# Key/query tile ahead of the transposes of the probabilities in a fused two-layer cross-attention kernel

**Trace summary.** One profiled execution on the slowest core, in us unless ns is written; L12 is line 12 of the kernel. 1 busy time (PEld: TensorE's weight loads), 2 busy tenths in 40 slices (PEclk: granted clock), 3 DMA queues, 4 the chain that ended last, 5 costly groups with the idle time before them and its releaser, 6 DMA issues.

```text
span 850.4 us, 18223 instructions
## 1 busy us (share of the span) xinstructions
PE 812.4 (96%) x6128; PEld 727.0 (85%) x6128; DVE 598.8 (70%) x1169; ACT 534.3 (63%) x1235; POOL 375.0 (44%) x607
## 2 busy tenths in 40 slices
PE   5788988899999999999999999999999999999998
PEld 5567877688899999999999898999999999998898
DVE  5877766566776777676776878776776767778754
ACT  4556465645776667667676777767676666667631
POOL 3443312745454445335436654543454444436520
PEclk9999999999999999999999999999999999999999
DMA  5520000100010101001030100110020001001000
GB/s 174 200 77 25 2 2 14 50 25 1 14 50 14 39 13 52 25 12 40 21 111 15 51 25 14 39 50 27 13 59 17 25 12 49 26 14 43 8 26 25
DMA packets 18073, 31.89 MB, mean 38 GB/s; under 512 B 2513, under 2 KB 6098, under 8 KB 17746
## 3 DMA queue, kind: packets, MB, share of 16 engines
q1 hardware_dynamic: 17138, 26.77, 10.2%
q10 hardware_dynamic: 864, 4.19, 1.3%
HBM read 29.91 MB, written 1.05 MB: 36 GB/s over the span
## 4 chain that ended last, share of the span: by engine, by line
PE 82%; DVE 9%; ACT 4%; issue 3%; POOL 1%; DMA 0%; ACTq 0%; DVEq 0%; POOLq 0%
PE ps_proj L1498 17%; PE ps_proj L1499 16%; PE ps_proj L1500 16%; PE ps_trans L1523 6%; PE ps_score L1498 4%; PE ps_score L1500 4%; PE ps_score L1499 4%; PE ps_ctx L1498 3%; PE ps_ctx L1499 3%; PE ps_ctx L1500 3%; DVE shift L1176 3%; PE ps_score L1611 1%; PE ps_score L1623 1%; ACT e L799 1%; PE ps_ctx L1645 1%
## 5 line engine op out<-in xcount | busy, mean ns | idle before, releaser
L558 POOL TENSOR_SCALAR probs<-probs,rden 128x257 f32<-128x257 f32 x256 | 120.7, 486 | 301.0 <-DVE rden L1075 300.1
L963 ACT ACTIVATE pt_hi<-ps_trans 128x512 fp32r<-128x512 f32 x128 | 76.7, 599 | 72.2 <-PE ps_trans L1523 71.7
L743 ACT ACTIVATE probs<-ps_score,nmax 128x257 f32<-128x257 f32 x256 | 118.4, 472 | 1.3 <-issue 0.8
L1436 DVE TENSOR_TENSOR pt_lo<-ps_trans,pt_hi 128x512 fp32r<-128x512 f32 x128 | 88.2, 689 | 28.9 <-ACT pt_hi L963 27.7
L529 POOL TENSOR_TENSOR w_lo<-w_raw,w_hi 128x512 fp32r<-128x512 f32 x72 | 97.3, 1359 | 19.0 <-ACT w_hi L704 19.0
L1262 DVE SCALAR_TENSOR_TENSOR kt_lo<-ps_proj,cols,kt_hi 128x512 fp32r<-128x512 f32 x64 | 48.0, 751 | 57.2 <-ACT kt_hi L839 57.2
L1069 DVE TENSOR_REDUCE nmax<-ps_score 128x2 f32<-128x514 f32 x128 | 86.7, 678 | 0.0
L1262 DVE SCALAR_TENSOR_TENSOR qt_lo<-ps_proj,cols,qt_hi 128x512 fp32r<-128x512 f32 x64 | 48.1, 751 | 53.4 <-ACT qt_hi L839 53.3
L1498 PE MATMUL ps_proj<-ht_hi,w_lo 128*128 128x512 f32 (+1 forms) x192 | 79.7, 415 | 1.7 <-DVE ht_lo L1131 1.1
L839 ACT ACTIVATE kt_hi<-ps_proj,cols 128x512 fp32r<-128x512 f32 x64 | 44.2, 690 | 56.6 <-PE ps_proj L1500 53.6
L839 ACT ACTIVATE qt_hi<-ps_proj,cols 128x512 fp32r<-128x512 f32 x64 | 44.1, 690 | 54.8 <-PE ps_proj L1500 45.4
(11 more groups left out here) (197 smaller groups left out, 2558.2 us busy)
## 6 DMA issues: line engine op xcount, KB each, us to landing
w_raw<-in_weights SPq DMA_DIRECT2D x86, 256.0 KB, 2.7
x_sb<-in_x SPq DMA_DIRECT2D x4, 256.0 KB, 3.1
ct_raw<-in_ctxt SPq DMA_DIRECT2D x4, 256.0 KB, 3.6
vrow<-in_vrows ACTq DMA_DIRECT2D x1, 1024.0 KB, 4.7
vtmp<-in_vrows ACTq DMA_DIRECT2D x1, 1024.0 KB, 7.7
vrow<-in_vrows ACTq DMA_DIRECT2D x1, 768.0 KB, 3.7
xn<-in_vrows ACTq DMA_DIRECT2D x1, 768.0 KB, 5.8
rows<-in_rows SPq DMA_DIRECT2D x1, 640.0 KB, 5.6
```

Source lines behind the costliest of these rows:

```text
L558: last = nc.gpsimd.tensor_scalar(e, e, rden[:, slot, c:c + 1], 1.0, ALU.mult, ALU.mult)
L743: last = nc.scalar.activation(probs[:, slot, c, 0:KEYS1], score_banks(n, KEYS1)[:, c, :], ACT.Exp, bias=nmax[:, slot, c:c + 1], accum_out= ...
L963: nc.scalar.activation(pt_hi[:, n % 2, :], ps_trans[:, :], ACT.Copy).then_inc(A1.pt_hi, 1)
L1436: nc.vector.tensor_tensor(pt_lo[:, n % 2, :], ps_trans[:, :], pt_hi[:, n % 2, :].bitcast(f32), ALU.subtract).then_inc(A1.pt_lo, 1)
```

**Timings so far.**

| | value |
|---|---|
| median of 3 runs | 849.87 us (848.05 to 852.08) |
| profiled execution, its own time | 852.22 us |
| its span | 850.4 us |
| PE busy | 812.4 us (96%) |
| PEld busy | 727.0 us (85%) |
| DVE busy | 598.8 us (70%) |
| ACT busy | 534.3 us (63%) |
| POOL busy | 375.0 us (44%) |
| PE's share of the chain that ended last | 82% |
| mean granted TensorE clock | 0.996 |

**Computes.**

```python
def _cross_attention(q_in, kv_in, wq, bq, wk, bk, wv, bv, wo, bo, bias_k, bias_v):
    qh = (q_in @ wq + bq).reshape(b, q_len, H, K)          # H = 16, K = 128
    kh = (kv_in @ wk + bk).reshape(b, t, H, K)
    vh = (kv_in @ wv + bv).reshape(b, t, H, K)
    kh = jnp.concatenate([kh, broadcast(bias_k)], axis=1)  # 257 keys
    vh = jnp.concatenate([vh, broadcast(bias_v)], axis=1)
    weights = softmax(einsum('bqhk,bthk->bhqt', qh, kh) / sqrt(K))
    ctx = einsum('bhqt,bthk->bqhk', weights, vh).reshape(b, q_len, H * K)
    return ctx @ wo + bo

x = x + _cross_attention(layer_norm(x), ctx_2048, ...)     # twice
x = x + gelu(layer_norm(x) @ w_fc1 + b_fc1) @ w_fc2 + b_fc2
```

**Change tried.** In a step that turns no norm batch and has a key/query tile, TensorE does that tile ahead of the transposes. ScalarE takes the tile's high part ahead of the high part of the turned probabilities, and VectorE does the same with the low parts. The steps that turn a batch keep their order. No work is added or taken away.

```diff
 # ScalarE
+            def probs_hi(it, n):
+
+                act.wait_ge(A1.turned, it * ITEMS + (n + 1 + SEED))
+                nc.scalar.activation(pt_hi[:, n % 2, :], ps_trans[:, :], ACT.Copy).then_inc(A1.pt_hi, 1)
...
-                    act.wait_ge(A1.turned, it * ITEMS + (n + 1 + SEED))
-                    nc.scalar.activation(pt_hi[:, n % 2, :], ps_trans[:, :], ACT.Copy).then_inc(A1.pt_hi, 1)
                     turning = b_turned is not None and which != "last"
                     if turning:
+                        probs_hi(it, n)
                         context_hi1(it, which, n - 1)
                     if has_kq(which, n):
...
                         kq_hi_of(w, j, h, kq_bias(w, which, it, n), kq_bank())
+                    if not turning:
+                        probs_hi(it, n)
 # VectorE
+            def probs_lo(it, n):
+
+                dve.wait_ge(A1.pt_hi, it * ITEMS + (n + 1 + SEED))
+                nc.vector.tensor_tensor(pt_lo[:, n % 2, :], ps_trans[:, :], pt_hi[:, n % 2, :].bitcast(f32),
+                                        ALU.subtract).then_inc(A1.pt_lo, 1)
...
-                    dve.wait_ge(A1.pt_hi, it * ITEMS + (n + 1 + SEED))
-                    nc.vector.tensor_tensor(pt_lo[:, n % 2, :], ps_trans[:, :], pt_hi[:, n % 2, :].bitcast(f32),
-                                            ALU.subtract).then_inc(A1.pt_lo, 1)
...
                     if turning:
+                        probs_lo(it, n)
                         context_lo1(it, which, n - 1)
...
                         kq_lo_of(w, j, h, kq_bias(w, which, it, n), kq_bank())
+                    if not turning:
+                        probs_lo(it, n)
 # TensorE
                     if turning:
                         batch_turned(n)
-                    transposes(it, n)
-                    if turning:
+                        transposes(it, n)
                         context(it, n - 1)
                     if has_kq(which, n):
                         kq_tile(n)
+                    if not turning:
+                        transposes(it, n)
```

**After the run.** New time over old: 0.9978, so close to no change.

| | before | after |
|---|---|---|
| median of 20 runs | 849.56 us | 847.86 us |
| ratio (95% interval) | | 0.9978 (0.9968 to 0.9988) |
| profiled execution: span | 850.4 us | 845.4 us |
| first to last score block of the long rounds | 596.03 us | 593.88 us |

A forecast was written before the change was run, and what follows sets the result against it. TensorE was taken to bound the long rounds. From 849.9 us, 1.3 us of shorter waits came off and 0.8 us of new waits went on, giving 849.4 us, range 847 to 852.5, no change that can be told.

The forecast's parts named there:

- Waits where TensorE stood: TensorE, long rounds: earlier low parts take most waits not behind norm-batch turns and most of 0.5 us before L1850; 1 to 1.5 us.
- The plain steps: Query tile's low part in a plain step: ends 0.17 us before the scores that may read it; would come about 0.4 us sooner.
- The steps behind the turning pairs: First plain step behind a turning pair: tile waits for ht_lo, 0.2 to 0.3 us at three places, under 1 us together.
- The parts of the probabilities: They come about 2 us later at no cost: the context reading them is a step (4.7 us) away.
- The strongest way to slower: VectorE steps with statistics, norm batch or odd value tile: later pt_lo, cx_lo queue ahead; TensorE waits 0.3 us in about 15.

**Why the prediction was right about the range and mis-sized the gain.**

The forecast was 849.4 us, no change that can be told, from 1.3 us gained and 0.8 us lost. Measured were 847.86 us against 849.56 us, ratio 0.9978 (0.9968 to 0.9988): inside the range, and a small gain that can be told. The stretch between the first and the last score block of the long rounds lost 2.15 us where the sum had 0.5 us; the range of 847 to 852.5 us was wide beside the 1.7 us that the sum had not in it.

**The main cause.** TensorE waited less for the low parts of the key and query tiles, which are ready earlier (2.0 us); its own new order of matmuls made other gaps shorter (1.1 to 1.4 us); new waits behind the norm batches took 1.25 us back. The two attentions of the second layer run as eight long rounds of 16 steps. In a step TensorE does scores, four transposes of the probabilities, a key or query tile, context, and a value or output tile. Between the first and the last score block of these rounds the time fell from 596.03 to 593.88 us, by 2.15 us. It is a sum of gains and one loss:

| what | us |
|---|---|
| waits of TensorE for the low part of a key or query tile, at three places | -1.60 |
| step 0 of the first round, whose transposes no longer stand ahead of its tile | -0.08 |
| the scores of all other steps, which wait less for the query's low part | -0.44 |
| all other matmuls of these steps | -1.28 |
| a new wait for the low part of the normalised input, at three places | +1.25 |

A difference of 0.01 us to the numbers elsewhere is rounding.

The first and the third line, 2.04 us together, are low parts that are ready earlier: with the tile and its two parts ahead of the transposes and the parts of the probabilities, the query's low part ends 4.01 us behind the start of its step's scores instead of 4.45. With TensorE's new order kept and only ScalarE's and VectorE's put back it ended at 4.79, and the same stretch took 612.21 us and the kernel 868.13 us. The second line and 1.06 of the 1.28 us of the fourth are there in that kernel too, where the low parts are late, so they come with TensorE's order and not with the low parts. Why the fourth is there is open.

**Waits where TensorE stood, forecast as 1 to 1.5 us back.** About right: 0.43 us in the first two steps of the first round, 0.62 us ahead of the turn in step 11 of the round that ends the first attention, 0.63 us ahead of the scores in the last round, together 1.68 us. Of the first, 0.08 us is the step 0 of the table above. With the new order in three steps alone, the turn again came 0.62 us earlier. The kernel before waited there as follows (the profile's timeline of TensorE):

```profile
209.57 0.39 PE L1498 MATMUL ps_score<-kt_hi,qt_lo 128*128 128x258 f32 x1 [0.93 <-DVE qt_lo L1262]
...
479.48 0.66 PE L1850 MATMUL ps_proj<-ident,xn 128*128 128x128 f32 x4 [0.52 <-DVE kt_lo L1262]
...
787.29 0.39 PE L1498 MATMUL ps_score<-kt_hi,qt_lo 128*128 128x258 f32 x1 [1.20 <-DVE qt_lo L1262]
```

After the change the first waited 0.49 us, the second is not listed, and the third waited 0.60 us.

**The plain steps, forecast as gaining nothing since the query's low part was 0.17 us early.** This is the step that failed. They gave 1.71 us, about as much as the waits: 0.44 us at the scores, and 1.28 us in the other matmuls, for whose order the forecast had no term. The slack of 0.17 us was read rightly, and in the step it was read from, nothing was lost: the weight load waited, but the matmuls kept their pace of 0.12 us. Kernel before, TensorE and its weight loads:

```profile
599.17 0.40 PE L1500 MATMUL ps_proj<-w_hi,ct_hi 128*128 128x512 f32 x1
599.29 0.19 PEld L1498 LDWEIGHTS ps_score<-kt_hi,qt_lo 128*128 128x128 f32 x1 [0.15 <-DVE qt_lo L1262]
599.41 0.28 PE L1498 MATMUL ps_score<-kt_hi,qt_lo 128*128 128x258 f32 x1
...
599.53 0.28 PE L1499 MATMUL ps_score<-kt_lo,qt_hi 128*128 128x258 f32 x1
```

The ten loads with such a wait cost at most 0.02 us each. Elsewhere a low part as early did delay the scores: of 24 steps in which it ended 0.15 to 0.20 us ahead of the first matmul, six lost 0.03 to 0.07 us, 0.28 us together. They stand ahead of steps 0 and 2 of the rounds without a norm batch. One of them, kernel before, end of step 1 of the second round, VectorE, TensorE and its weight loads:

```profile
285.32 0.75 DVE L1262 SCALAR_TENSOR_TENSOR qt_lo<-ps_proj,cols,qt_hi 128x512 fp32r<-128x512 f32 x1 [1.08 <-ACT qt_hi L839]
...
286.14 0.28 PE L1500 MATMUL ps_proj<-w_hi,cx_hi 128*128 128x256 f32 x1
286.19 0.19 PEld L1498 LDWEIGHTS ps_score<-kt_hi,qt_lo 128*128 128x128 f32 x1
286.26 0.32 PE L1498 MATMUL ps_score<-kt_hi,qt_lo 128*128 128x258 f32 x1
...
286.42 0.28 PE L1499 MATMUL ps_score<-kt_lo,qt_hi 128*128 128x258 f32 x1
```

The low part ends at 286.07. The load would start with the matmul before it, at 286.14, and starts at 286.19, 0.12 us behind the low part's end; the first matmul is then held for 0.16 us instead of 0.12. In the changed kernel:

```profile
281.88 0.75 DVE L1268 SCALAR_TENSOR_TENSOR qt_lo<-ps_proj,cols,qt_hi 128x512 fp32r<-128x512 f32 x1 [1.64 <-ACT qt_hi L839]
...
283.12 0.28 PE L1512 MATMUL ps_proj<-w_hi,cx_hi 128*128 128x256 f32 x1
283.13 0.19 PEld L1510 LDWEIGHTS ps_score<-kt_hi,qt_lo 128*128 128x128 f32 x1
...
283.24 0.28 PE L1510 MATMUL ps_score<-kt_hi,qt_lo 128*128 128x258 f32 x1
...
283.37 0.29 PE L1511 MATMUL ps_score<-kt_lo,qt_hi 128*128 128x258 f32 x1
```

The low part ends at 282.63, half a microsecond ahead of the load, which starts with the matmul before it. The Trainium skill, "TensorE: Matmul & The Clock Gate", in the section on the architectural detail of the array, says that TensorE's queue can take weight loads ahead of matmuls in flight; these rows agree, with the load 0.11 us ahead of its own matmul.

The larger part lies elsewhere. In the table, "at the scores" is the gap ahead of the first score matmul of a step and the gap behind it; all is summed over the four rounds without a norm batch, from start to start of the matmuls, against the kernel before (us):

| kernel | at the scores | all other gaps | sum |
|---|---|---|---|
| changed kernel | -0.41 | -0.75 | -1.16 |
| new order on TensorE alone | +9.13 | -0.75 | +8.38 |
| new order in these four rounds alone | -0.42 | -0.65 | -1.07 |
| new order in the steps with a query tile alone | -0.40 | -0.28 | -0.68 |
| new order in the steps with a key tile alone | 0.00 | +0.10 | +0.10 |

Two thirds of what these rounds gained is in the second column, and it is the same with low parts that come later than before. It is spread over many gaps of some thousandths of a us, and no wait is listed there. The transposes' own cost only moved: the first matmul behind them held the next for 0.31 us instead of 0.23 when it was the tile's, and holds it for 0.20 instead of 0.12 now that it is the context's. What makes the other gaps shorter, why it takes both kinds of steps, and why most of it lies in the last step of one round and the first six of the next, was not found.

**The steps behind the turning pairs, forecast as a new wait of 0.2 to 0.3 us at three places.** A turning pair is two steps that also transpose a batch of the next layer norm; the tile of the step behind them reads ht_lo, the low part of the normalised input. The mechanism was right, the size 1.24 us instead of 0.8. In the changed kernel:

```profile
525.47 0.68 DVE L1060 TENSOR_TENSOR ht_lo<-xn,ht_hi 128x512 fp32r<-128x512 f32 x1
...
525.83 0.28 PE L1512 MATMUL ps_score<-kt_hi,qt_hi 128*128 128x258 f32 x1
526.29 0.47 PE L1510 MATMUL ps_proj<-ht_hi,w_lo 128*128 128x512 f32 x1 [0.18 <-DVE ht_lo L1060]
526.60 0.40 PE L1511 MATMUL ps_proj<-ht_lo,w_hi 128*128 128x512 f32 x1
```

The scores would have let the tile start at 525.95 (525.83 + 0.12). ht_lo ends at 526.15, the forecast's 0.2 us; the tile starts 0.14 us behind that, which the forecast left out, and its first matmul holds the next for 0.31 us instead of 0.23 (526.29 to 526.60). That is 0.42 us a place. With the old order in these three steps the kernel took 846.58 us and the wait was gone.

**The parts of the probabilities, forecast to move for nothing.** Right for the new order in all plain steps: TensorE's transposes and context have no wait for them in the changed kernel between 190 and 790 us. With the new order in the steps with a key tile alone it did not hold: there the transposes of step 1 of the first round waited 1.18 us for the low part of the probabilities.

**The strongest way to slower, a queue on VectorE in its full steps, 854.4 us.** It did not come about. In the rounds without a norm batch no step got longer by as much as 0.03 us, nor did any other step but the three above.

**What to carry to other kernels.**

A wait that is listed for a weight load is not yet lost time, and a loss need not be listed: ten loads with 0.15 to 0.18 us listed cost next to nothing, six with nothing or 0.23 us listed cost 0.28 us together. The starts of the matmuls behind the load tell. For a tile that will start as soon as its input is there, add to the input's end the time to the start (0.14 us here) and the restart (0.08 us here): that is the difference between 0.2 and 0.42 us a place. Do not take the order of the matmuls for free or put the whole gain down to the waits: of 2.15 us net, 1.28 us of gain was in matmuls that wait for nothing listed. An order changed in every step is not the sum of its halves: queries alone changed the stretch by +0.10 us, keys alone by +0.11, both by -2.15. At two places the trace shows why, a tile or its transposes then waits for the part of the step before, which stayed in its old place; for the plain steps it does not. In the rounds without a norm batch alone the new order shortened the stretch by 1.05 us. Keep the old order where an input is made too late for the new one, as in the three steps behind the turning pairs, worth 1.2 us more.

**What the runs showed of the hardware.**

- With only TensorE's order changed, the weight load of the scores started 0.05 us behind the end of the query's low part in 54 of 62 query steps, and 0.12 to 0.13 us behind it in the other eight.
- A matmul behind a stop holds the next one longer: the first of the scores 0.22 us instead of 0.12 (258 columns), the first of a tile 0.31 instead of 0.23 (512 columns). The first matmul behind four transposes does the same with no wait ahead of it: 0.31 instead of 0.23 (512 columns, kernel before), 0.20 instead of 0.12 (256 columns, changed kernel).
- So a stop costs more than the wait that is listed: 0.18 us were listed three times, and the steps were 0.40 to 0.43 us longer.
- With the same matmuls in the same order, low parts that ended 0.78 us later cost 18.3 us over 118 moved tiles, though neither ScalarE nor VectorE is busy for more than 70% of the span in the changed kernel.
